# Attention scores of two heads in the two row halves of TensorE, without zero rows

**Trace summary.** One profiled execution on the slowest core, in us unless ns is written; L12 is line 12 of the kernel. 1 busy time (PEld: TensorE's weight loads), 2 busy tenths in 40 slices (PEclk: granted clock), 3 DMA queues, 4 the chain that ended last, 5 costly groups with the idle time before them and its releaser, 6 DMA issues.

```text
span 915.0 us, 15748 instructions
## 1 busy us (share of the span) xinstructions
PE 824.5 (90%) x4909; PEld 538.3 (59%) x4909; DVE 648.0 (71%) x1378; ACT 471.6 (52%) x781; POOL 543.4 (59%) x617
## 2 busy tenths in 40 slices
PE   4896997998898899998999979899989999899996
PEld 3685763554454445454544535355568887788885
DVE  6785995898887787898877938855544566565646
ACT  3452324665555555565556655566753443466641
POOL 7994432397867875789787796855050534243434
PEclk9999998999999999999999989899999999999998
DMA  6469579434237882343963112131479901233318
GB/s 224 148 185 252 198 133 145 116 88 130 75 116 143 170 205 84 100 138 94 206 138 122 70 36 76 53 100 53 157 237 225 251 14 64 85 109 103 101 44 267
DMA packets 98604, 120.25 MB, mean 131 GB/s; under 512 B 15607, under 2 KB 79162, under 8 KB 97338
## 3 DMA queue, kind: packets, MB, share of 16 engines
q1 hardware_dynamic: 95118, 110.84, 45.2%
q0 software_dynamic: 3408, 8.43, 2.7%
HBM read 57.66 MB, written 61.71 MB: 130 GB/s over the span
## 4 chain that ended last, share of the span: by engine, by line
PE 38%; issue 24%; POOL 21%; DMA 6%; DVE 6%; ACT 2%; SPq 2%; POOLq 0%; DVEq 0%; ACTq 0%
POOL qkp L991 6%; PE mx L1842 4%; PE o L1953 4%; PE st L1937 4%; POOL avp L1028 3%; POOL avp L1010 2%; DMA ain<-sa 2%; PE pg L2044 2%; DMA sa<-qksb 2%; PE pu L2033 1%; POOL mraw L1049 1%; PE pg L2045 1%; PE pg L2046 1%; ACT pt L1253 1%; POOL aout L1028 1%
## 5 line engine op out<-in xcount | busy, mean ns | idle before, releaser
L1253 ACT ACTIVATE pt<-st 128x1024 f32<-128x1024 f32 (+3 forms) x320 | 274.5, 894 | 166.7 <-PE st L1937 91.5
L1457 DVE TENSOR_REDUCE mxp<-mx 128x1 f32<-128x512 f32 (+1 forms) x468 | 288.1, 662 | 83.3 <-PE mx L1842 62.9
L1842 PE MATMUL mx<-ks,qs 128*128 128x512 f32 (+3 forms) x640 | 228.9, 411 | 9.0 <-DVE mxp L1457 6.2
L1937 PE MATMUL st<-qs,ks 128*128 128x512 f32 (+3 forms) x640 | 196.6, 392 | 27.8 <-ACT pt L1253 21.8
L1842 PEld LDWEIGHTS mx<-ks,qs 128*128 128x128 f32 x640 | 114.4, 192 | 140.3 <-DVE mxp L1457 82.0
L1953 PE MATMUL o<-pt,v 128*17 128x512 f32 (+3 forms) x1280 | 154.7, 557 | 0.0
L1937 PEld LDWEIGHTS st<-qs,ks 128*128 128x128 f32 x640 | 113.6, 195 | 63.4 <-ACT pt L1253 42.0
L1010 POOL TENSOR_TENSOR avp<-aexp,ain 128x256 f32<-128x256 f32 (+1 forms) x64 | 79.9, 1281 | 73.0 <-ACT aexp L1284 73.0
L991 POOL TENSOR_TENSOR qkp<-ain 128x256 f32<-128x256 f32 (+1 forms) x64 | 97.3, 1554 | 18.9 <-DMA ain<-sa 18.9
L1028 POOL TENSOR_TENSOR avp<-avp 128x128 f32<-128x128 f32 (+2 forms) x144 | 92.9, 675 | 0.0
L1116 POOL DMA_INDIRECT yrows<-xin,rows x39 | 38.2, 981 | 70.2 <-ACT xin L1336 70.2
(11 more groups left out here) (252 smaller groups left out, 1589.1 us busy)
## 6 DMA issues: line engine op xcount, KB each, us to landing
hrows<-pad SPq DMA_DIRECT2D x17, 1032.0 KB, 8.9
mraw<-wmoe SPq DMA_DIRECT2D x17, 384.0 KB, 4.2
wsp<-mhi SPq DMA_DIRECT2D x17, 384.0 KB, 6.7
wsp<-mraw SPq DMA_DIRECT2D x17, 384.0 KB, 6.5
ain<-sa SPq DMA_DIRECT2D x16, 384.0 KB, 3.1
rows<-hrows SPq DMA_DIRECT2D x39, 129.0 KB, 2.1
qs<-sq SPq DMA_DIRECT2D x18, 256.0 KB
ks<-sq SPq DMA_DIRECT2D x18, 256.0 KB
```

The costliest lines, as they stand in the source:

```text
L1253: act.activation(pt[:, s % 2, pr, :, off:CH], st[pr][:, :, off:CH], ACT.Exp).then_inc(exped, 1)
L1457: dve.tensor_reduce(mxp[:, u % 2, r, pairs[0]:pairs[-1] + 1, e, k0 // CH], bank[:, 0:w * len(pairs)].rearrange("p (s k) -> p s k", k=w), A ...
L1842: last = pe.matmul(bank[:, n * w:(n + 1) * w], qs[g % 2][:, pair, e, q0:q0 + P], ks[g % 2][:, pair, k0:k0 + w], start=n == 0, stop=not dia ...
L1937: last = pe.matmul(st[pr][:, e, off:CH], ks[g % 2][:, pr, kb * P:(kb + 1) * P], qs[g % 2][:, pr, e, c * CH + off:(c + 1) * CH], start=True ...
```

**Starting point.**

| what | value |
|---|---|
| time, median of 3 | 911.85 us |
| profiled execution: time / span | 916.83 us / 915.0 us |
| granted TensorE clock, mean | 0.964 |
| PE busy | 824.5 us (90%) |
| PEld (weight loads) busy | 538.3 us (59%) |
| DVE busy | 648.0 us (71%) |
| POOL busy | 543.4 us (59%) |
| ACT busy | 471.6 us (52%) |

**Task.**

```python
q, k = _rope(q, k)
scores = jnp.einsum('bqhd,bkhd->bhqk', q, k) * HEAD_DIM ** (-0.5)
scores = jnp.where(causal[None, None], scores, jnp.finfo(scores.dtype).min)
attn = jax.nn.softmax(scores, axis=-1)
ctx = jnp.einsum('bhqk,bkhd->bqhd', attn, v).reshape(B, S, N_HEADS * HEAD_DIM)
x = x + ctx @ wo
```

**Change tried.** Head e of a pair now has rows 64e to 64e+47 of both stacks, and its maxima (or ones) rows 64e+48 and 64e+49. A maximum product takes 48 rows and a score product 50, of the half of its head. Queries of the two heads share one tensor of half the size (the other half stays reserved), with no zero rows; so the clearing on GpSimd, a cleared tensor in DRAM (sz) and their semaphores go. The first key stack is set to one on all its rows instead of the last 32; the second stack's first parts load at an earlier tile.

```diff
+HALF = P // 2
-CLEAR_FROM = 4
+STACK_FROM = 10
...
-        qs = [sb("qs0", [P, 2, 2, T], F32R, s2)]
+        qs = [sb("qs0", [P, 2, T], F32R, s2)]
+        sb("hold0", [P, 2, T], F32, s2)
...
-                rows = slice(KROWS * e + HD * b, KROWS * e + HD * b + HD)
+                rows = slice(HALF * e + HD * b, HALF * e + HD * b + HD)
                 if n < STACK_PARTS // 2:
-                    piece, base, into = (0, 0, 1)[b], 0, qs[g % 2][rows, :, e, cols]
+                    piece, base, into = (0, 0, 1)[b], 0, qs[g % 2][rows, :, cols]
...
-                        sp.dma_start(qs[g % 2][2 * KROWS:2 * KROWS + 2, n, e, c * CH:(c + 1) * CH].bitcast(F32), rows2).then_inc(nr_in[u % 4], 16)
+                        sp.dma_start(qs[g % 2][HALF * e + KROWS:HALF * e + KROWS + 2, n, c * CH:(c + 1) * CH].bitcast(F32), rows2).then_inc(nr_in[u % 4], 16)
...
-            pool.memset(qs[0][:, :, :, :].bitcast(F32), 0.0).then_inc(q_zero[0], 1)
...
-                if CLEAR_FROM <= t < CLEAR_FROM + 8:
-                    clear_stack(t - CLEAR_FROM)
...
-            dve.memset(ks[0][96:128, :, :].bitcast(F32), 1.0).then_inc(k_ones, 1)
+            dve.memset(ks[0][:, :, :].bitcast(F32), 1.0).then_inc(k_ones, 1)
...
+                half = slice(HALF * e, HALF * e + KROWS)
                 for n, pair in enumerate(pairs):
-                    last = pe.matmul(bank[:, n * w:(n + 1) * w], qs[g % 2][:, pair, e, q0:q0 + P],
-                                     ks[g % 2][:, pair, k0:k0 + w], start=n == 0, stop=not diagonal and n == len(pairs) - 1)
+                    last = pe.matmul(bank[:, n * w:(n + 1) * w], qs[g % 2][half, pair, q0:q0 + P],
+                                     ks[g % 2][half, pair, k0:k0 + w], start=n == 0, stop=not diagonal and n == len(pairs) - 1)
...
-                    last = pe.matmul(st[pr][:, e, off:CH], ks[g % 2][:, pr, kb * P:(kb + 1) * P],
-                                     qs[g % 2][:, pr, e, c * CH + off:(c + 1) * CH], start=True, stop=not diagonal)
+                    half = slice(HALF * e, HALF * e + KROWS + 2)
+                    last = pe.matmul(st[pr][:, e, off:CH], ks[g % 2][half, pr, kb * P:(kb + 1) * P],
+                                     qs[g % 2][half, pr, c * CH + off:(c + 1) * CH], start=True, stop=not diagonal)
```

More of the change, by code:

```diff
@@ L280, in block_program @@
         s12 = s2.enter_context(ExitStack())
-        qs.append(sb("qs1", [P, 2, 2, T], F32R, s12))
+        qs.append(sb("qs1", [P, 2, T], F32R, s12))
+        sb("hold1", [P, 2, T], F32, s12)
         ks.append(sb("ks1", [P, 2, T], F32R, s12))
@@ L477, in block_program @@
         v_ones = sem("v_ones")
-        q_zero = [sem(f"q_zero{i}") for i in range(2)]
         k_ones = sem("k_ones")
@@ L482, in block_program @@
         zb_set = sem("zb_set")
-        sz_out = sem("sz_out")
         mx_ready = sem("mx_ready")
@@ L716, in neg_out @@
                         rows2 = nmr[4 * e + 2 * n:4 * e + 2 * n + 2, u % 2, :]
-                        sp.dma_start(qs[g % 2][2 * KROWS:2 * KROWS + 2, n, e, c * CH:(c + 1) * CH].bitcast(F32), rows2).then_inc(nr_in[u % 4], 16)
-            sp.wait_ge(zb_set, 1)
-            sp.dma_start(sz.rearrange("a b c (x n) -> (a b c x) n", n=CH // 2), zb[0:8 * T * 2 // CH, :].bitcast(F32)).then_inc(sz_out, 16)
+                        sp.dma_start(qs[g % 2][HALF * e + KROWS:HALF * e + KROWS + 2, n, c * CH:(c + 1) * CH].bitcast(F32), rows2).then_inc(nr_in[u % 4], 16)
             for t in range(NT):
@@ L728, in _ @@
                     sp.wait_ge(k_ones, 1)
-                    sp.wait_ge(q_zero[0], 1)
                 if FIRST_TILES + 2 <= t < FIRST_TILES + 5:
@@ L744, in _ @@
                     t = n // 2
-                    if t == 0:
-                        for par in range(2):
-                            sp.wait_ge(sa_out[par], 16 * (NT // 2))
                     aq_out(t)
@@ L755, in _ @@
                         load_stack(0, slice(FIRST_COLS + CH, T), stk_in[0])
-                    if t == CLEAR_FROM + 8:
-                        sp.wait_ge(q_zero[1], 1)
-                    if CLEAR_FROM + 8 <= t < CLEAR_FROM + 11:
+                    if t == STACK_FROM:
+                        sp.wait_ge(sx_out, 16 * NCH)
+                    if STACK_FROM <= t < STACK_FROM + 3:
                         for part in range(2):
-                            stack_part(1, 2 * (t - CLEAR_FROM - 8) + part, slice(0, T), stk_in[1])
+                            stack_part(1, 2 * (t - STACK_FROM) + part, slice(0, T), stk_in[1])
             for par in range(2):
@@ L775, in _ @@
             next_a = 2
-            sp.dma_start(ks[1][2 * KROWS:P, :, :].bitcast(F32), ks[0][2 * KROWS:P, :, :].bitcast(F32)).then_inc(stk_in[1], 16)
+            for e in range(2):
+                ones2 = slice(HALF * e + KROWS, HALF * e + KROWS + 2)
+                sp.dma_start(ks[1][ones2, :, :].bitcast(F32), ks[0][ones2, :, :].bitcast(F32)).then_inc(stk_in[1], 16)
             for part in range(STACK_PARTS // 2, STACK_PARTS):
@@ L816, in _ @@
                         sp.wait_ge(av_done, UNIT_LAST[(g - 1) * NCH - 1] + 1)
-                    if 0 <= at <= STACK_PARTS:
+                    if 0 <= at < STACK_PARTS:
                         stack_part(g, at, slice(0, T), stk_in[g % 2])
@@ L1835, in max_piece @@
                 if i == PIECE_END[FIRST_COLS // CH] or i > 0 and UNITS[PIECES[i - 1][0]][0] != g:
-                    pe.wait_ge(stk_in[g % 2], 16 * (12, 13, 25, 26)[g])
+                    pe.wait_ge(stk_in[g % 2], 16 * (12, 14, 24, 26)[g])
                 q0 = c * CH + r * P
```

**Predicted.** TensorE was taken to bound the attention stage: overlap gains of 51, some 10 and 10 us, less 31 us for shape changes, net about 40 us, a third taken back, gave -26 us: 886 us, between 858 and 920 us.

**Effect.** The kernel now needs 8.7% more time.

The changed kernel takes 995.18 us (median of 4 runs, 986.24 to 1000.5) against 914.04 us: ratio 1.087, 95% interval 1.0759 to 1.098. It is slower, and far outside the range that was forecast. The profiled execution took 1000.5 us; its span is 998.7 us, 83.7 us longer than before.

A forecast was written before the change was run, and what follows sets the result against it.

The forecast's parts named there:

- TensorE bounds the attention stage: Attention stage, roughly 160 to 680 us: TensorE is the limit, busy for 85.16 and 82.93 us in two 90 us stretches.
- each holds the array for 0.23 us: Plain steps: each of two 128-row score products takes 0.23 us; 224 full pairs give 51 us, narrower ones some 10 more.
- The two halves run side by side: Score products of a head pair: in different row halves, the second can run beside the first, saving 0.23 us per full pair.
- Maximum products overlap rarely, 10 us: Maximum products in row halves: they seldom overlap because VectorE frees one bank at a time; 10 us allowed as gain.
- A change of shape costs 0.08 us: Around masked score pairs and masked maximum products: each switch between whole array and halves costs 0.08 us, 31 us in all.
- The number of masked maximum products: In the cost of shape changes: 64 masked maximum products, two changes each, counted within the 31 us.
- VectorE and the fixed order of its work give a third back: Attention stage: a third of TensorE's 40 us gain is lost, as VectorE has only 13 of 90 us to spare.
- the net is -26 us: Whole kernel: TensorE's work falls by about 40 us, a third is taken back, leaving 26 us less time.
- The clearing is off the path and counts nothing: Clearing on GpSimd that the change removes: it lies off the path, so its removal gains nothing.
- The strongest rival, 943 us, in which the halves don't overlap: Row halves: each stationary load waits for the product before, so no overlap, while shape changes cost 31 us; about 943 us.

**Why the prediction was wrong.**

The prediction was 886 us, 26 us faster; the kernel became 81 us slower. The main cause of that is TensorE's clock. Products over 48 and 50 rows took the granted clock from 0.964 to 0.832, and 41 steps that had run at 2.4 GHz ran at 1.2 GHz instead: 189.2 us instead of 125.1, which is 64.1 of the 83.7 us by which the profiled execution grew. The clock fell about as often as before (16 times, before 15), but it stayed low for 338.1 us in all instead of 68.5. Taking 64 rows of each half in place of 48 or 50, with nothing else changed, brought 0.883 to 0.901 and 947.97 to 962.24 us, against 0.799 to 0.833 and 993.95 to 1025.13 us; so rows in use are a part of the cause, though not of all of the loss. With the row halves alone undone in the same layout the kernel took 914.84 us, as before.

Point by point:

- *TensorE bounds the attention stage.* Right, and more so after the change: in the 90 us from 320 us on VectorE was busy for 60.30 us instead of 77.00, ScalarE for 40.28 instead of 50.52 and GpSimd for 52.77 instead of 67.02, with TensorE at a clock of 0.65 instead of 0.96.
- *The failed step: every term of the sum took its price from rows at the higher clock, as "each holds the array for 0.23 us".* The clock was taken as given, without a reason. It was not: the change itself moved it. The same o products, left alone by the change, held the array for 0.98 us at one level and 1.83 us at the other. No term of the sum and no rival stood for this, which is why the range missed the time as well.
- *The two halves run side by side.* Right: 535 of 640 score products began within 30 ns of another score or maximum product, none before.
- *Maximum products overlap rarely, 10 us.* Wrong in number: 343 of 640 did, 147 of them beside a score product alone, a pairing that the prediction did not count.
- *A change of shape costs 0.08 us.* Too small. With only the maximum products in halves, going there and back cost about 0.38 us for one product (0.42 instead of 0.23 us, and 0.65 instead of 0.46 us for a score pair), about 0.19 us a change, and that kernel took 970.89 us at a clock of 0.956. With only the scores in halves a pair side by side took 0.43 instead of 0.46 us and the maximum product behind it 0.44 instead of 0.23, and that kernel took 946.59 us. The changed kernel keeps scores and maxima in one shape, so it pays this mainly around the masks and the o products: there it is 0.42 us from a maximum product to the o products instead of 0.31, a change that the sum left out. The number of masked maximum products was too small as well: there are 84 of them, not 64. The Trainium skill ("TensorEngine Tiling (Array Packing)", Tiling Modes, Key Properties) says that changing the tiling mode drains TensorE; the trace agrees, with these times.
- *VectorE and the fixed order of its work give a third back; the net is -26 us.* Not borne out in its size, apart from the clock: the 88 steps at the higher clock in both traces gained 7.5 of 274.8 us: 9.1 us in plain steps, and 1.6 us lost in steps with masks. So even without the clock the gain would have been about half of the forecast: 2.7% of the 528.6 us of all steps is an estimated 14 us. How much of that goes back to VectorE and how much to the changes of shape, the runs don't separate.
- *The clearing is off the path and counts nothing.* Right: GpSimd had 6.92 us less to do at the start, and its next operation began at 7.53 us instead of 7.83.
- *The strongest rival, 943 us, in which the halves don't overlap.* They did. The rival had the direction and not the reason.

It would be tempting to put the low clock down to idle time: overlapping pairs finish sooner, so TensorE waits more. Idle time may begin some of the stretches at the lower level, but it does not explain how long they last. In the changed kernel the clock fell at 150.7 and at 314.5 us with TensorE busy for 9.77 and 9.52 of the 10 us before, and stayed low for 71.7 and 64.9 us. With both heads in one half, so that no two products run side by side (the second head then gets the scores of the first), the clock fell at 83.2 us (TensorE had been busy for 7.39 of the 10 us before), where it falls in every kernel of the case. It then stayed at 0.50 for 925 us, in which TensorE was busy for 921.45 us, and the kernel took 1297.66 us. With the scores in halves and the maxima over all rows the pairs overlap and the clock is 0.949. The Trainium skill ("TensorE: Matmul & The Clock Gate", "HAM oscillation — how this bites in real kernels") tells of the lower clock as what follows idle gaps between bursts of products; the fall at 83.2 us, with gaps before it, goes with that, but the 925 us behind it don't, since the clock stayed low with hardly a gap.

The first step began 12.9 us later than before. Until then the clock was at the lower level for 31.6 us instead of 6.9; at half speed the 24.7 us more are an estimated 12.4 us lost. This goes with the maximum products that are done ahead of the steps: with the maxima alone in halves the first step began at 153.2 us, with the scores alone in halves at 144.0 us, against 142.1 us before and 154.9 us with the change.

What stays open: what exactly the chip counts. Rows in use matter, but not in proportion: with only one of the two kinds of product in halves the clock stayed at 0.949 and 0.956, with both it fell to 0.83, and with 64 rows it was 0.57 from 160 to 230 us, lower than the 0.77 with 48 and 50. With the same rows in use the clock was 0.832 where pairs ran side by side and 0.631 and 0.652 where none did; so it may be the rows at work at one time that count, which no run tested by itself. Other numbers of rows, and masks in row halves, were not tried.

**What to carry to other kernels.**

A rewrite that leaves out zero rows doesn't make a TensorE product shorter: with both heads in one half, where no two products run side by side, a pair of score products over 50 rows took 0.73 us at the higher clock and 1.22 us at the lower, as a pair over all 128 rows had before the change. And it can lower the clock at which all products run; so read the granted clock stretch by stretch, before and after, and compare steps at equal clock. In no run here did row halves pay on the whole. The 9.1 of 183.4 us gained in plain steps at equal clock suggest, without showing it, that they could where two products really run side by side, where all products between changes have the same shape, and where the rows of the half are filled. If the clock falls while TensorE is busy, look at the shape of its products, not at its waits.

**What the hardware showed that was not expected.**

- TensorE busy with hardly a gap at half clock: 921.45 of 925 us at 0.50, with products over 48 and 50 rows of one half between the masks and the o products.
- Rows of zeros are worth time: 64 rows instead of 48 or 50, with the same products otherwise, took the clock from 0.833 to 0.883 in the profiled executions and the span from 992.2 to 960.4 us.
- A maximum product over 48 rows between score pairs over 128 costs about 0.38 us beyond its own 0.23 us, at the higher clock, for the two changes of shape.
